# One transformer block with conditioning on one core: a re-ordered set-up and first turn, MLP weight parts subtracted on GpSimd, the embedding in bf16, v evicted by two engines

## The chip, the core and the metric

The kernel runs on one core of a Trainium2 chip. The core has five engines that run their own instruction streams and meet only through semaphores: TensorE (PE in the rows; its weight loads are PEld), VectorE (DVE), ScalarE (ACT), GpSimd (POOL) and SyncE (SP), which here only issues DMA transfers; ScalarE issues some too. SBUF is the working memory of 128 partitions, PSUM the memory that TensorE writes its products into, in banks of 128 x 512 float32 values. The metric is the device time of one execution in microseconds (us).

## What is computed

64 sequences of 64 tokens with 256 features go through one transformer block whose normalisations and gates depend on a vector `c` per sequence, and then through a second conditioned norm with quantised weights. Cut to what matters:

```python
ada = silu(c) @ W_ada + b_ada            # six vectors of 256 per sequence
shift_msa, scale_msa, gate_msa, shift_mlp, scale_mlp, gate_mlp = split(ada, 6)
h = ln(x) * (1 + scale_msa) + shift_msa
x = x + gate_msa * attn(h)               # 16 heads of 16, softmax over 64 tokens, W_qkv, W_proj
h = ln(x) * (1 + scale_mlp) + shift_mlp
x = x + gate_mlp * (gelu(h @ W_fc1 + b_fc1) @ W_fc2 + b_fc2)     # hidden size 1024

cq = clip(round(c * 127 / max|c|), -128, 127) * max|c| / 127     # per sequence
wq = clip(round(w / mean|w|), -1, 1) * mean|w|                   # w: 512 x 256
scale, shift = split(cq @ wq.T + b1, 2)
out = x * rsqrt(mean(x*x) + 1e-6) * rms_weight * (1 + scale) + shift
```

## The kernel before, in words

The 4096 tokens are cut into 8 tiles of 512 tokens (8 sequences). Turn t works on the attention of tile t and the MLP of tile t-1, and on the last norm of tile t-2. Turns 0, 1, 7 and 8 are written out; turns 2 to 6 are one loop body. Each engine's order is written by hand in its own function `body(t, ...)`, with `first_turn` for turn 0 and `last_turn` for turn 8; nothing is scheduled by a program.

Products of float32 accuracy are made of three products of float32r values: every operand is split into a rounded part "hi" (a cast on ScalarE) and the remainder "lo" (a subtraction on VectorE, or from the change on partly on GpSimd), and hi*hi, lo*hi and hi*lo are added in PSUM. So the weights `Wqkv`, `Wp`, `W1` and `W2` are each cast and subtracted once, and so are the activations `hT1` (input of the attention), `oT` (its output; it shares memory with `hT2`, so the rows call its remainder `hT_lo` as well), `hT2` (input of the MLP) and `gT` (after the gelu).

PSUM is used in four places. `lg` is four banks for logits; `gb` is two banks that the ring `gemm` hands out in a fixed order of names, `tb` two banks of the ring `misc`. A name may be filled only when the name two places ahead of it in its ring has been emptied.

A turn with attention goes on TensorE like this: v of both halves of the tile (`v0`, `v1`), keys (`k0`, `k1`), queries (`q0`, `q1`), the transposed input of the MLP (`h2_0`, `h2_1`), logits `s0`, the rest of the second MLP product of the turn before (`fc2_1`), `s1`, eight chunks of the first MLP product (`fc1`) with the transposed row maxima in between (`turn_max`), the transposed input of the next tile (`rows_of_next`: `h1_0`, `h1_1`), the shifted logits `sT0`, part of `fc2_0`, sums and values of the first half of the heads (`first_sums`, `first_values`), `sT1`, those of the second half, the rest of `fc2_0`, and the output projection (`proj0`, `proj1`). VectorE takes the row maxima (`maxima`), ScalarE the exponentials (`probabilities`) and the gelus. The attention output is divided by its sum: ScalarE takes the inverse by a logarithm and an exponential (`inverse`), VectorE refines it by one Newton step and multiplies (`attended`), ScalarE rounds the result and VectorE subtracts (`attended_rest`). Then come the gate (`gated`, rows `hn<-gb,gate`) on VectorE and the residual sum (`x1`) on GpSimd, which `statistics` of the second norm reads. GpSimd also makes `rs` (the inverse deviations), the shifts (`shift_columns`, rows `whole<-hS,mod`), `x_res`, and the gated sums of the MLP.

In the set-up, ahead of turn 0, SyncE loads weights and tile 0 (`x_in`) on its queue, ScalarE the small constants on its own. Turn 0 has no MLP work, so nothing covers its waits; the one-time work stands there: splits of the weights, the modulation vectors (`modulation`), the bias of v taken through the projection (`bv`, then `bp` and `gated_bias`, which SyncE sends to the scratch in HBM for the gates), and the quantised embedding. Of that last, VectorE computes `cq` (eight small steps `link`ed by a semaphore, each waiting for the one before), the mean of |w| (`wst`), the integers of the weights in `Wc`, and TensorE transposes `cq` and sums `wst` in a bank called `aux` of the ring `gemm`.

The places that the change touches, with the lines of the profile:

- ScalarE: L876 (cast of Wqkv, two halves by rows), L929 (`values`: eviction of v1), L955 (rounding of the attention output, inside `second_inverse`), L966 (cast of Wp), L973 and L1032 (casts of W1 and W2), L893 and L897 (evictions of keys and queries).
- VectorE: L1167 (Wqkv_lo), L1174 to L1196 (constants, `cq`), L1188 (sum of |w|), L1207, L1211 and L1224 (`attended`), L1264 (`mlp_weights`: W1_lo in turn 0, W2_lo in turn 1), L1279 (`values`: eviction of v0 in four copies), L1291 (`attended_rest`), L1311 to L1331 (quantised weights), L1352 to L1354 (`embedding`).
- GpSimd: L1548 (`power`), L1555, L1664 (`x_res`), L1691 (x1).
- TensorE: L510 (modulation), L617 (gates), L696 and L698 (aux), L705 (bv), L723 (embedding, float32).

In the loop v0 is evicted by VectorE and v1 by ScalarE, and each engine has the other half's bank free of it.

## Time and profile before

| | |
|---|---|
| runs of the kernel | 466.08, 461.12 and 463.65 us; median 463.65 |
| the profiled execution | 460.53 us, of which the span from first to last instruction is 458.7 us |
| granted TensorE clock, mean over the span | 0.985 of full speed |
| busy: PE, DVE, ACT, POOL | 412.6, 340.8, 263.2, 182.4 us (90, 74, 57 and 40% of the span) |
| the chain that ended last, by engine | PE 63%, DVE 16%, ACT 14%, issue 4% |

The tenths of the page show TensorE at 9 in nearly all of the 40 slices from the sixth on and at 3 to 8 in the first five, that is in the first 57 us. A turn of the loop takes 50.94 us.

The rows of a trace read like this. A row of the timeline is: start in us, duration in us, engine, line of the kernel, operation, tile written <- tiles read, the shapes, xN for N instructions merged (then the duration runs from the first start to the last end), and in brackets how long the engine had been idle before and which instruction's end released it. "SPq" and "ACTq" are the queues of SyncE and ScalarE issuing a DMA. A row of the chain is: start, duration, engine, tile and line; each piece is what the next one waited for.

### The profile page before, as it was taken

What the parts mean: (1) busy time and instruction counts of PE and PEld (TensorE: products, weight loads), DVE (VectorE), ACT (ScalarE), POOL (GpSimd) and SP (SyncE); (2) the same over time, 40 slices, a digit from 0 to 9 for tenths busy, and PEclk for the clock granted to TensorE, in tenths of its full rate; (3) what the DMA queues carried; (4) which work ended last, traced back from release to release, by engine and by line L of the source; (5) the groups of instructions that cost most, each with busy time, mean ns of one, the idle gap of its engine ahead of it and who ended that gap; (6) DMA issues with size and microseconds to landing.
All of it is one profiled execution on the core that took longest, in us unless ns stands there. A gap on an engine that the chain in (4) does not pass through costs nothing.

```text
span 458.7 us, 12890 instructions
## 1 busy us (share of the span) xinstructions
PE 412.6 (90%) x5284; PEld 341.0 (74%) x5284; DVE 340.8 (74%) x657; ACT 263.2 (57%) x438; POOL 182.4 (40%) x162
## 2 busy tenths in 40 slices
PE   3778766999999999999999999999999999979895
PEld 3457554788787788778787878778777878759794
DVE  3967897965689666976687757967688668837995
ACT  1346427683748644883848653883758563872571
POOL 3200424121554247252645157252735157114482
PEclk9999989899999999999999999999999999999898
DMA  8905036420410461017310551018210740068002
GB/s 244 300 4 111 1 102 154 84 59 1 94 47 25 116 142 46 0 39 168 70 46 23 137 118 46 0 55 178 45 46 23 159 95 3 20 138 169 1 24 69
DMA packets 25180, 36.69 MB, mean 80 GB/s; under 512 B 5952, under 2 KB 15616, under 8 KB 24896
## 3 DMA queue, kind: packets, MB, share of 16 engines
q1 hardware_dynamic: 23600, 35.49, 31.7%
q10 hardware_dynamic: 1552, 0.80, 0.7%
q8 instruction: 21, 0.34, 0.3%
q14 instruction: 7, 0.06, 0.0%
HBM read 31.50 MB, written 4.78 MB: 79 GB/s over the span
## 4 chain that ended last, share of the span: by engine, by line
PE 63%; DVE 16%; ACT 14%; issue 4%; DMA 1%; POOL 1%; SPq 0%; POOLq 0%; ACTq 0%; DVEq 0%
PE gb L532 29%; PE tb L532 9%; ACT pT L909 5%; PE gb L562 4%; PE lg L589 4%; PE lg L586 3%; PE lg L532 3%; ACT qk L893 2%; DVE v L1279 2%; PE lg L638 2%; PE gb L638 2%; DVE stage L1207 2%; DMA x_in<-in_x 1%; ACT L1043 1%; PE gb L762 1%
## 5 line engine op out<-in xcount | busy, mean ns | idle before, releaser
L919 ACT ACTIVATE gT_hi<-gb,b1T 128x512 fp32r<-128x512 f32 x56 | 38.6, 689 | 49.3 <-PE gb L532 46.9
L1548 POOL TENSOR_TENSOR rs<-ve,halves 128x4 f32<-128x4 f32 (+1 forms) x17 | 18.8, 1108 | 100.4 <-DVE ve L1093 97.5
L1555 POOL TENSOR_TENSOR whole<-hS,mod 128x512 f32<-128x512 f32 x30 | 36.8, 1247 | 32.2 <-DVE hS L1099 21.1
L532 PE MATMUL gb<-hT_hi,W_hi 128*128 128x512 f32 x112 | 48.1, 429 | 1.1 <-issue 1.0
L532 PE MATMUL gb<-hT_lo,W_hi 128*128 128x512 f32 x112 | 45.3, 404 | 0.0
L532 PE MATMUL gb<-hT_hi,W_lo 128*128 128x512 f32 x112 | 44.8, 400 | 0.0
L1691 POOL TENSOR_TENSOR x<-x_res,hn 128x512 f32<-128x512 f32 x14 | 18.2, 1322 | 65.1 <-DVE hn L1299 65.1
L1242 DVE TENSOR_REDUCE nmax<-lg 128x32 f32<-128x2048 f32 x16 | 36.6, 2286 | 6.4 <-PE lg L589 6.4
L1236 DVE TENSOR_TENSOR gT_lo<-whole,gT_hi 128x512 fp32r<-128x512 f32 x56 | 38.4, 709 | 0.7 <-ACT whole L921 0.7
L921 ACT ACTIVATE whole<-gb,b1T 128x512 f32<-128x512 f32 x56 | 38.2, 681 | 0.0
L1108 DVE TENSOR_TENSOR hT_lo<-whole,hT_hi 128x512 fp32r<-128x512 f32 x30 | 27.4, 953 | 12.2 <-ACT hT_hi L936 12.2
L929 ACT COPY v<-gb 64x256 f32<-64x256 f32 x32 | 11.7, 367 | 41.2 <-PE gb L532 40.9
L909 ACT ACTIVATE pT<-lg 128x2048 f32<-128x2048 f32 x16 | 30.1, 1882 | 9.1 <-PE lg L586 9.0
L1603 POOL TENSOR_TENSOR xo<-xo,vec 128x512 f32<-128x512 f32 x14 | 21.6, 1543 | 34.5 <-DVE xo L1270 34.5
L562 PE MATMUL tb<-W_hi,gT_hi 128*128 128x256 f32 x112 | 33.6, 300 | 0.0
L532 PE MATMUL gb<-hT_hi,Wqkv_hi 128*128 128x512 f32 x64 | 27.0, 422 | 6.8 <-DVE v L1279 2.7
L532 PE MATMUL tb<-W_hi,gT_hi 128*128 128x256 f32 x112 | 32.1, 286 | 0.0
L586 PEld LDWEIGHTS lg<-qk 32*128 32x128 f32 x1024 | 31.4, 187 | 0.3
L532 PE MATMUL tb<-W_lo,gT_hi 128*128 128x256 f32 x112 | 31.4, 281 | 0.0
L532 PE MATMUL tb<-W_hi,gT_lo 128*128 128x256 f32 x112 | 31.4, 281 | 0.0
L562 PE MATMUL tb<-W_lo,gT_hi 128*128 128x256 f32 x112 | 31.4, 280 | 0.0
L562 PE MATMUL tb<-W_hi,gT_lo 128*128 128x256 f32 x112 | 31.3, 280 | 0.0
(207 smaller groups left out, 1258.3 us busy)
## 6 DMA issues: line engine op xcount, KB each, us to landing
vec<-scr SPq DMA_DIRECT2D x14, 768.0 KB, 8.4
gate<-scr SPq DMA_DIRECT2D x16, 512.0 KB, 6.4
x_in<-in_x SPq DMA_DIRECT2D x7, 512.0 KB, 3.6
out_rows<-xo SPq DMA_DIRECT2D x14, 256.0 KB, 2.2
vec<-in_w_fc SPq DMA_DIRECT2D x2, 1024.0 KB, 9.6
qk<-scr SPq DMA_DIRECT2D x2, 768.0 KB, 13.7
stage<-in_w_qkv SPq DMA_DIRECT2D x1, 768.0 KB, 8.5
qk<-in_w_ada SPq DMA_DIRECT2D x1, 512.0 KB, 5.6
```

The source lines that it names most:

```text
L532: last = mm(dst, stationary(a, k), moving(b, k), start=(k == 0 and n == 0), stop=(k == chunks - 1 and n == len(PAIRS_HI_LO) - 1))
L562: last = mm(bank[:, s * D:(s + 1) * D], src[a][:, k, tok:tok + P], w[b][:, k, 0:D], start=(k == 0 and s == 0 and n == 0), stop=(k == chunk ...
L586: last = mm(lg[:, i, tk], both, qall[strip, c, tk], start=False, stop=True, skip_group_check=True)
L909: nc.scalar.activation(pT[:, c * NI:(c + 1) * NI, :], lg[:], ACT.Exp).then_inc(*logit.signal_emptied(f"sT{c}", t))
L919: nc.scalar.activation(gT[0][:, j, :], gemm.bank(n, t)[:], ACT.Gelu_apprx_tanh, bias=b1T[:, j:j + 1])
L921: nc.scalar.activation(whole[:, j % WHOLE, :], gemm.bank(n, t)[:], ACT.Gelu_apprx_tanh, bias=b1T[:, j:j + 1]).then_inc(*gemm.signal_emptie ...
L1108: v.tensor_tensor(dst[1][:, c, :], hw[:, c, :], dst[0][:, c, :], ALU.subtract).then_inc(ready, 1)
L1236: v.tensor_tensor(gT[1][:, j, :], whole[:, j % WHOLE, :], gT[0][:, j, :], ALU.subtract).then_inc(g_ready, 1)
L1242: v.tensor_reduce(nmax[:, c, :, :], lg[:].rearrange("p i (b m) -> p i b m", b=NB), AX.X, ALU.max, negate=True).then_inc(*logit.signal_empt ...
L1548: g.tensor_tensor(dst, src, halves[:, 0:src.shape[1]], ALU.pow).then_inc(ready, 1)
L1555: g.tensor_tensor(hw[:, c, :].rearrange("p (b n) -> p b n", b=NB), hS[:, c, :].rearrange("p (b n) -> p b n", b=NB), mod[:, c, :].unsqueeze ...
L1603: g.tensor_tensor(xo[:, s, :], xo[:, s, :], vec2[:, s, 2, :], ALU.add).then_inc(y_ready, 1)
```

## The change

The diff has these parts.

1. Set-up. `x_in` is issued by ScalarE as its first transfer and no longer third on SyncE's queue. The transposed weights `w1T` of the embedding (512 KB) leave the set-up; they are loaded in turn 0 after the second modulation, into `Wada2`. Wqkv is cast and subtracted in three pieces by columns (keys, queries, values), and TensorE starts the keys when the first piece and the first half of `hT1` are there (`columns_by_chunk`). The product `bv` moves ahead of turn 0, behind the gates in the bank `lg`. `cq` is computed in `xo`.
2. Turn 0. The order of the products becomes k0, q0, k1, s0, q1, s1, max0, v0, sT0, max1, v1; `aux` leaves the ring. VectorE does maxima and parts of both halves one after the other; the statistics of the next tile follow at once. ScalarE evicts v0, casts W1 between q0 and k1 and between k1 and q1, and casts W2 at the end of the turn. `rows_of_next` comes ahead of the second sums. The remainder of the next tile's input comes ahead of `gated`.
3. W1_lo and W2_lo move from VectorE to GpSimd (`weight_remainder`, two subtractions of 128 x 1024 each), W1 in turn 0 ahead of the next tile's `rs`, W2 in turn 1 ahead of `x_res`. W2 is loaded in turn 0, when W1_lo is done.
4. The embedding moves into turn 1: `magnitudes` after the statistics, `quantised` after the second `parts` (where the subtraction of W2 was), `embedding` ahead of the next tile's columns; its integers are written as bf16 (`Wq`, `cqT`) and TensorE multiplies those. `aux` and `emb` are names of the ring `misc` in turn 1.
5. Every turn: v0 and v1 are each evicted half by VectorE (`lower_values`, partitions 0 to 63 of the bank) and half by ScalarE (`upper_values`). The second copy of VectorE waits for ScalarE's, and its end frees the bank.
6. Every turn: ScalarE rounds the first half of the attention output (`attended_rounded(0)`) ahead of `second_inverse`, and VectorE subtracts it ahead of the second `attended`.
7. SyncE sends the second half of the vectors of tile 0's last norm only when turn 1's attention output is ready (`oT_ready`).

The core of the diff:

```diff
+QKV_COLS = (slice(D, 2 * D), slice(0, D), slice(2 * D, 3 * D))
@@ SyncE
-            sp.dma_start(x_in[:], x_v[0]).then_inc(x_in_ready, 16)
-            sp.dma_start(Wc, w1T).then_inc(quant_in, 16)
@@ ScalarE
+            nc.scalar.dma_start(x_in[:], x_v[0]).then_inc(x_in_ready, 16)
...
+                def upper_values(n):
+
+                    act.wait_ge(*gemm.filled(n, t))
+                    for j in range(PAR):
+                        last = nc.scalar.copy(value_to(n, 1, j), value_from(n, t, 1, j))
+                    last.then_inc(upper_values_out, 1)
...
+                    probabilities(1)
+                    attended_rounded(0)
                     second_inverse()
+                    attended_rounded(1)
@@ VectorE
+                def lower_values(n):
+
+                    dve.wait_ge(*gemm.filled(n, t))
+                    v.tensor_copy(value_to(n, 0, 0), value_from(n, t, 0, 0))
+                    dve.wait_ge(upper_values_out, (t - 1) * 2 + int(n[1]) + 1)
+                    v.tensor_copy(value_to(n, 0, 1), value_from(n, t, 0, 1)
+                                  ).then_inc(*gemm.signal_emptied(n, t))
...
-                    attended()
-                    attended_rest()
+                    for c in range(KC):
+                        attended(c)
+                        attended_rest(c)
@@ GpSimd
+            def weight_remainder(splits, hi, ready):
+
+                for k, (src, w) in enumerate(splits):
+                    pool.wait_ge(hi, k + 1)
+                    g.tensor_tensor(w[1], src, w[0], ALU.subtract).then_inc(ready, 1)
...
                 if attn and not mlp:
+                    weight_remainder(mlp_splits[0:KC], w1_hi, w1_ready)
                     next_rstd(t)
+                    next_columns(t)
+                if attn and not late and mlp:
+                    weight_remainder(mlp_splits[KC:], w2_hi, w2_ready)
                 if attn:
                     wait(pool, x1_ready, t * 2)
```

Where instructions stand on an engine is shown in the following pieces of its order: line, operation, tile written <- tiles read, shape, xN for N in a row.

VectorE in the set-up, behind the columns of tile 0, before (`vec` is `tok_vec`, the gates from the conditioning; `x_res<-bqk` the bias of v spread out; `cst` the first step of `cq`):

```order
L1167 TENSOR_TENSOR Wqkv_lo<-stage,Wqkv_hi 128x768 x2
L1108 TENSOR_TENSOR hT_lo<-whole,hT_hi 128x512 x2
L1172 TENSOR_TENSOR bk_s<-bqk,par_s 128x4
L1174 COPY x_res<-bqk 128x256
L1179 TENSOR_TENSOR vec<-lg,pT 64x512
L1183 CAST sel<-pT 128x128
L1185 CAST idb<-idn 128x128
L1188 TENSOR_REDUCE wst<-x 128x1
L1190 TENSOR_REDUCE cst<-pT 64x1
```

and of the change (`x_res<-vec,bp` is the gated bias):

```order
L1180 TENSOR_TENSOR Wqkv_lo<-stage,Wqkv_hi 128x2x256
L1229 TENSOR_TENSOR bk_s<-bqk,par_s 128x4
L1231 COPY x_res<-bqk 128x256
L1163 TENSOR_TENSOR hT_lo<-whole,hT_hi 128x512
L1180 TENSOR_TENSOR Wqkv_lo<-stage,Wqkv_hi 128x2x256
L1163 TENSOR_TENSOR hT_lo<-whole,hT_hi 128x512
L1239 TENSOR_TENSOR vec<-lg,pT 64x512
L1242 TENSOR_TENSOR bp<-lg,bp 128x256
L1243 TENSOR_TENSOR x_res<-vec,bp 64x256
L1180 TENSOR_TENSOR Wqkv_lo<-stage,Wqkv_hi 128x2x256
L1247 CAST sel<-pT 128x128
L1249 CAST idb<-idn 128x128
```

The sum of |w| (L1188) is gone from here; `bp` and the gated bias, which stood behind the second maxima, and the third piece of Wqkv_lo stand ahead of the steps of `cq`, which follow in both.

GpSimd in turns 0 and 1 (`rs` is the inverse deviations of a norm, `whole` a shift, L1664 is `x_res`, `x` is x1), before:

```order
L1555 TENSOR_TENSOR whole<-hS,mod 128x512 x2
L1548 TENSOR_TENSOR rs<-ve,halves 128x4
L1664 TENSOR_TENSOR x_res<-x_in,gate 128x1024
L1555 TENSOR_TENSOR whole<-hS,mod 128x512 x2
L1691 TENSOR_TENSOR x<-x_res,hn 128x512 x2
L1548 TENSOR_TENSOR rs<-ve,halves 128x4
L1573 TENSOR_TENSOR nm<-nm,rs 128x4
L1555 TENSOR_TENSOR whole<-hS,mod 128x512 x2
L1664 TENSOR_TENSOR x_res<-x_two,gate 128x1024
```

and of the change:

```order
L1630 TENSOR_TENSOR whole<-hS,mod 128x512 x2
L1647 TENSOR_TENSOR W_lo<-vec,W_hi 128x1024 x2
L1623 TENSOR_TENSOR rs<-ve,halves 128x4
L1630 TENSOR_TENSOR whole<-hS,mod 128x512 x2
L1749 TENSOR_TENSOR x_res<-x_in,gate 128x1024
L1775 TENSOR_TENSOR x<-x_res,hn 128x512 x2
L1623 TENSOR_TENSOR rs<-ve,halves 128x4
L1654 TENSOR_TENSOR nm<-nm,rs 128x4
L1630 TENSOR_TENSOR whole<-hS,mod 128x512 x2
L1647 TENSOR_TENSOR W_lo<-vec,W_hi 128x1024 x2
L1749 TENSOR_TENSOR x_res<-x_two,gate 128x1024
```

Two subtractions of 128 x 1024 stand new in each of the two turns, and `x_res` of turn 0 comes after the shifts and no longer ahead of them.

VectorE at the end of a turn of the loop (`stage` is the attention output and its inverse, L1207 and L1268 the Newton step), before:

```order
L1207 SCALAR_TENSOR_TENSOR stage<-stage 128x512
L1211 SCALAR_TENSOR_TENSOR stage<-gb,stage 128x512
L1224 TENSOR_TENSOR stage<-lg,stage 128x512
L1207 SCALAR_TENSOR_TENSOR stage<-stage 128x512
L1211 SCALAR_TENSOR_TENSOR stage<-lg,stage 128x512
L1291 TENSOR_TENSOR hT_lo<-stage,hT_hi 128x512 x2
```

and of the change:

```order
L1268 SCALAR_TENSOR_TENSOR stage<-stage 128x512
L1272 SCALAR_TENSOR_TENSOR stage<-gb,stage 128x512
L1356 TENSOR_TENSOR hT_lo<-stage,hT_hi 128x512
L1287 TENSOR_TENSOR stage<-lg,stage 128x512
L1268 SCALAR_TENSOR_TENSOR stage<-stage 128x512
L1272 SCALAR_TENSOR_TENSOR stage<-lg,stage 128x512
L1356 TENSOR_TENSOR hT_lo<-stage,hT_hi 128x512
```

The first subtraction moved ahead of the second half's three steps.

## Rows read from the trace of the kernel before

**Rows 1.** Busy by stretch: us, PE, PEld, DVE, ACT, POOL (instructions), PEclk, DMA, GB/s.

```profile
0.00:61.48 61.48, 39.25 (x556) 30.12 (x556) 45.31 (x100) 22.97 (x31) 15.66 (x15) 1.00 0.42 123
61.48:112.65 51.17, 46.48 (x600) 37.14 (x600) 39.41 (x79) 32.25 (x46) 9.84 (x8) 0.93 0.38 90
163.59:214.53 50.94, 49.37 (x648) 40.66 (x648) 38.10 (x75) 31.81 (x52) 23.08 (x20) 1.00 0.31 73
63.00:66.00 3.00, 2.86 (x14) 2.57 (x13) 2.96 (x6) 0.04 (x1) 0.00 (x0) 0.50 0.43 68
```

**Rows 2.** Chain of waits, set-up and turn 0: start, us, engine, tile, line.

```profile
1.91 6.37 DMA x_in<-in_x
35.75 1.73 PE lg L586 x64
58.46 2.98 DVE hT_lo L1108 x2
```

**Rows 3.** Timeline of VectorE, set-up and turn 0.

```profile
19.26 0.68 DVE L1108 TENSOR_TENSOR hT_lo<-whole,hT_hi 128x512 fp32r<-128x512 f32 x1
24.57 0.28 DVE L1196 TENSOR_SCALAR pT<-pT 64x256 f32<-64x256 f32 x1
32.76 2.29 DVE L1242 TENSOR_REDUCE nmax<-lg 128x32 f32<-128x2048 f32 x1 [2.79 <-PE lg L589]
```

**Rows 4.** Timeline of VectorE beside GpSimd, three places.

```profile
46.27 2.54 POOL L1664 TENSOR_TENSOR x_res<-x_in,gate 128x1024 f32<-128x1024 f32 x1 [1.70 <-DMA gate<-scr]
46.51 0.68 DVE L1215 TENSOR_TENSOR stage<-gb,stage 128x512 f32<-128x512 f32 x1
47.23 2.14 DVE L1207 SCALAR_TENSOR_TENSOR stage<-stage 128x512 f32<-128x512 f32 x1
...
59.17 1.71 POOL L1691 TENSOR_TENSOR x<-x_res,hn 128x512 f32<-128x512 f32 x1
59.69 1.74 DVE L1108 TENSOR_TENSOR hT_lo<-whole,hT_hi 128x512 fp32r<-128x512 f32 x1
...
221.54 1.30 POOL L1564 TENSOR_TENSOR pT<-pT,vec 128x512 f32<-128x512 f32 x1
221.59 1.41 DVE L1125 TENSOR_SCALAR hn<-x,mv,rs 128x256 f32<-128x256 f32 x1
```

**Rows 5.** Timeline, turn 0: exponentials, sums, a weight cast.

```profile
42.78 1.88 ACT L909 ACTIVATE pT<-lg 128x2048 f32<-128x2048 f32 x1
44.71 1.06 PE L638 MATMUL lg<-pT,ones 128*32 128x512 f32 x8 [0.97 <-ACT pT L909]
56.87 1.04 ACT L973 CAST W_hi<-vec 128x1024 fp32r<-128x1024 f32 x1
```

**Rows 6.** Timeline, turn 1: first MLP product, W2_lo.

```profile
79.71 0.54 PE L532 MATMUL gb<-hT_hi,W_hi 128*128 128x512 f32 x1 [1.02 <-issue]
83.39 2.35 DVE L1264 TENSOR_TENSOR W_lo<-vec,W_hi 128x1024 fp32r<-128x1024 f32 x2
```

**Rows 7.** Timeline, a loop turn from v to the logits.

```profile
216.27 1.73 DVE L1279 COPY v<-gb 64x256 f32<-64x256 f32 x4 [1.08 <-PE gb L532]
217.71 1.50 ACT L929 COPY v<-gb 64x256 f32<-64x256 f32 x4 [5.47 <-PE gb L532]
218.06 0.50 PE L532 MATMUL gb<-hT_hi,Wqkv_hi 128*128 128x512 f32 x1 [0.39 <-DVE v L1279]
222.47 1.08 ACT L871 ACTIVATE hn<-x,nm,rs 128x256 f32<-128x256 f32 x2
225.66 0.36 PE L589 MATMUL lg<-qk 32*64 32x128 f32 x7
```

**Rows 8.** Timeline, end of a loop turn: projection, ScalarE's last two steps.

```profile
211.37 0.36 PE L562 MATMUL gb<-Wp_hi,hT_hi 128*128 128x256 f32 x1 [0.43 <-DVE hT_lo L1291]
261.62 0.62 ACT L955 CAST hT_hi<-stage 128x512 fp32r<-128x512 f32 x1 [1.79 <-DVE stage L1211]
262.14 1.04 ACT L1055 COPY xo<-x 128x1024 f32<-128x1024 f32 x1
```

More of the change, by code:

```diff
@@ L490, in body @@
                     if isinstance(u, int) and u == 0:
-                        sp.wait_ge(w_ready, W_SPLITS)
+                        sp.wait_ge(w2_ready, KC)
                     for h in range(2):
+                        if isinstance(u, int) and u == 0 and h == 1:
+                            sp.wait_ge(oT_ready, 2 * KC)
                         sp.dma_start(vec2[h * SEQ:(h + 1) * SEQ, :, :, :],
@@ L618, in _ @@
                               start=(k == 0), stop=(k == KC - 1))
+            pe.wait_ge(proj_weights_in, 16)
+            pe.wait_ge(prep, PREP_BV)
+            for k in range(KC):
+                last = mm(lg[:, 2, 0:D], bvr[:, k, :], Wp32[:, k, :], start=(k == 0), stop=(k == KC - 1))
             last.then_inc(prep_pe, 1)
@@ new lines, in columns_by_chunk @@
+                def columns_by_chunk(name, col):
+                    wait(pe, *gemm.free(name, t))
+                    for k in range(KC):
+                        pe.wait_ge(hT1_ready, k + 1)
+                        for n, (a, b) in enumerate(PAIRS_HI_LO):
+                            last = mm(gemm.bank(name, t)[:], Wqkv[a][:, k, col:col + P], hT1[b][:, k, :],
+                                      start=(k == 0 and n == 0), stop=(k == KC - 1 and n == len(PAIRS_HI_LO) - 1))
+                    last.then_inc(*gemm.signal_filled(name, t))
@@ L796, in body @@
                     if isinstance(t, int) and t == 1:
-                        pe.wait_ge(prep, PREP_EMB)
+                        pe.wait_ge(prep, PREP_MOD2)
                     logits("s0", t)
+                if attn and not late:
+                    quantised_transposed()
                 if late and attn:
@@ L815, in body @@
                     fc1(fc1_names[5:8], t)
+                if attn and not late:
+                    embedded()
                 if more:
@@ L874, in _ @@
             act.wait_ge(weights_in, 16)
-            for k in range(KC):
-                nc.scalar.copy(Wqkv[0][:, k, :], Wqkv32[:, k, :]).then_inc(w_hi, 1)
+            for cols in QKV_COLS:
+                nc.scalar.copy(Wqkv[0][:, :, cols], Wqkv32[:, :, cols]).then_inc(w_hi, 1)
             for k in range(KC):
@@ L1028, in body @@
                     rounded(hT2[0], hw2, hw2_ready, u * KC, hT2_hi)
-                if mlp and attn and not late:
-                    act.wait_ge(fc2_weights_in, 16)
-                    for src, (hi, _) in mlp_splits[KC:]:
-                        nc.scalar.copy(hi, src).then_inc(w_hi, 1)
                 if mlp:
@@ L1102, in columns, with remainder @@
                                     ).then_inc(*ring.signal_emptied(n, turn))
-            def remainder(tile, dst, his, hw, ready):
-                for c in range(KC):
+            def remainder(tile, dst, his, hw, ready, chunks=range(KC)):
+                for c in chunks:
                     dve.wait_ge(his, tile * KC + c + 1)
@@ L1133, in columns_of_next, with columns_of_next_rest @@
                 columns(misc, ("h1_0", "h1_1"), turn, mod1)
-            def columns_of_next_rest(turn):
-                remainder(turn + 1, hT1, hT1_hi, hw1, hT1_ready)
+            def columns_of_next_rest(turn, chunks=range(KC)):
+                remainder(turn + 1, hT1, hT1_hi, hw1, hT1_ready, chunks)
             dve.wait_ge(prep_act, 1)
@@ L1485, in body @@
                 if attn and not late:
-                    embedding()
+                    magnitudes()
                 if mlp:
@@ L1523, in body @@
                     rest(fc1_names[4:5])
+                if attn and not late:
+                    embedding()
                 if more:
```

291 lines of the change are left out of this document (160 added, 131 removed).

## Prediction

> **What bounds the kernel now.** I read three views in this order. Busy time by stretch first [rows 1]: a loop turn (163.59 to 214.53) takes 50.94 us with TensorE busy for 49.37, so a loop turn can gain only the little that TensorE waits. Set-up and turn 0 take 61.48 us with TensorE busy for 39.25, and turn 1 takes 51.17 us; part of that ran at half clock (the stretch 63 to 66 shows 0.50). So the large sum lies ahead of 61.48. The chain of waits tells what TensorE waits for there [rows 2]: `x_in`, which lands at 1.91 + 6.37 = 8.28, then mostly VectorE, down to the remainder of the next tile's input, which ends at 61.44 and releases v of turn 1 at 61.48. Third, VectorE's timeline beside GpSimd's [rows 4], since the change gives GpSimd four long subtractions. A VectorE step that takes 0.68 alone [rows 3] takes 1.74 beside a GpSimd addition; a Newton step took 2.14 and ended at 49.37, when `x_res` (46.27 + 2.54 = 48.81) was over; a scaling took 1.41 beside a product of 1.30. The step at 46.51, which reads PSUM, took its 0.68 in the midst of `x_res`. So VectorE steps with SBUF operands alone wait for the end of GpSimd's running instruction, those with a PSUM operand don't; and in the pair at 59 us the two engines take turns (GpSimd's addition was held to 1.71 by VectorE's first subtraction, VectorE's second one by that addition).
>
> The Trainium skill, "GPSIMD Engine Reference", section Key points, says the same as a rule: GpSimd shares its SBUF interfaces with VectorE and contends with instructions that have two SBUF inputs or run in a two-port mode. It speaks against moving the weight remainders to GpSimd; the rows above agree, and the waits below are worked out from them. Without it turn 0 would come out 0.8 shorter and turn 1 2.4 shorter.
>
> **Set-up and turn 0.** `x_in` was third in SyncE's queue, issued at 1.91 [rows 2]; first in ScalarE's it can come less than 1.9 us sooner, and it shares the transfer engines with the weights it overtook: I take 0.7, bounds 0 and 1.9. VectorE's last subtraction of tile 0's input then ends at 19.26 + 0.68 - 0.7 = 19.25, plus 0.6 for the two small constants now ahead of it: X = 19.85. The first keys overlap with this, so TensorE starts as early as before.
>
> From X on, in steps of VectorE by their widths (0.68 for 512 columns): gates 0.7, `bp` 0.45, gated bias 0.45, third piece of Wqkv_lo 0.65, two casts 0.5, and the steps of `cq` 2.0, the last of 0.28 [rows 3] beginning at X + 4.45. Meanwhile keys and queries are evicted on ScalarE by X + 3.1, and the cast of half of W1 (1.04 [rows 5]) ends at X + 4.15; GpSimd begins its subtraction, 2.4 long like `x_res`, some 0.2 us ahead of that last step of `cq` and holds it until about X + 6.8. The first maxima (2.29 [rows 3]) end at X + 9.4, their parts at X + 10.3, the second maxima at X + 12.6 = 32.5. Before, they ended at 32.76 + 2.29 = 35.05: **2.5 us gained**. The gain is the sum of |w| and the wait for `aux`, which stood between these steps; the hold pays part of it back. Bounds: unheld 31.7; with both of GpSimd's pieces in the way (it starts one step sooner) 34.9.
>
> From the second maxima to v of turn 1 it took 61.48 - 35.05 = 26.4. Of the change: shifted logits 2.1 (0.4 for the maxima rows and 1.73 [rows 2]), exponentials 1.9, sums 1.1, shifted logits 2.1, exponentials 1.9, sums 1.1 [rows 5], inverse 1.25 (two passes of 0.62, the width of [rows 8]), then three VectorE steps of 0.7 with a short hold: 14.2. Then `x_res` (2.5 [rows 4]), which now follows the shifts, holds the remainder of the next input until about 16; three remainders of 0.65 to 17.8 (2.98 [rows 2] before, behind the gate), second modulation 0.95, first gate 0.7: 19.3. The evictions of v, the statistics, Wp and the modulation on TensorE lie beside this; if they did not, each would cost 1 to 2 us. v of turn 1 starts at 32.5 + 19.3 = 51.8, **9.7 us sooner**. Bounds: 54.2 (7.3 sooner) with both holds in the first stretch; 48.5 (13 sooner) without holds in either stretch and `x_in` a further 1.2 sooner.
>
> **Turn 1.** Before, the first MLP product started 79.71 - 61.48 = 18.2 after v [rows 6]. A loop turn's first logits start 225.66 - 214.53 = 11.1 after v [rows 7], the change's 10.9 (below). The maxima end 1.2 + 2.3 later, at 14.4. GpSimd has done the MLP input's shifts by 13.1 and starts W2_lo, two pieces of 2.4; VectorE's two remainders of that input take turns with them and end at 13.1 + 2 x (2.4 + 0.6) = 19.1, 0.9 later than before. `x_res` then holds the parts of the first maxima, and `quantised` (some 3.1 by my count: three passes of about 0.7 and five small steps with their links) takes the place of W2_lo on VectorE (2.35 [rows 6]). So the remainders after the gelu, which free the buffers of chunks 4 and 5, come some 1.4 late, and `embedding` holds `h1_1` 0.8 longer: the shifted logits are 3.1 later, less 0.5 at the projection. Turn 1: **2.5 to 2.6 us longer**. Bounds: 1 shorter, if VectorE gets both remainders in at once (then the half clock's 1.5 is saved too), 3.5 longer.
>
> The embedding's product, now in bf16, and the remainder of W1 on VectorE go from turn 0; the count above has no room for either. Transfers: W1 is behind 512 KB less; W2, w1T and the vectors are issued with a turn of cover. SyncE's new wait on `oT_ready` stands ahead of the next turn's MLP vectors and gates, which are needed 7 us into that turn or later.
>
> **Turns 2 to 7.** v0 took VectorE 1.73, 0.43 a copy, and TensorE waited 0.39 for it [rows 7]. Now ScalarE's two copies (1.50 / 4 = 0.37 each) run beside VectorE's first; VectorE's second waits for them and ends 1.25 after v0 is there, ahead of TensorE. But v1 takes VectorE the same 1.25, so the statistics start 0.9 later, and ScalarE's normalisation (222.47 before) starts where it did; the evictions of the queries are behind it. Of 0.55 at the keys 0.25 is left at the logits. At the end, the first remainder no longer waits for ScalarE's rounding at 261.62 [rows 8] but is done in the gap before the second half's steps: the 0.43 that TensorE waited for it [rows 8] goes, with its start-up 0.52, and 12 products of the first half cover the second remainder. Sum 0.77 a turn, six turns: **4.6 us sooner**. Bounds 0.2 and 1.07 a turn: 1.2 and 6.4. Turn 8 is unchanged.
>
> **Sum.** -9.7 + 2.5 - 4.6 = -11.8, on the profiled execution's 460.53: 448.7. That execution lies 3.1 below the median of the runs (463.65) and under their lowest; I go half of that way up: 450.5.
>
> **Rivals.**
> (a) GpSimd never holds VectorE at a bad place: 13 sooner, 1 shorter, 5 in the loop: 19, about 443. For it: the start of W1_lo and the last step of `cq` are 0.2 us apart. Against it: `x_res` alone held a Newton step for 1.4 [rows 4].
> (b) GpSimd holds VectorE at every place, and in the loop the later statistics eat the gain at v: -7.3 + 3.5 - 1.2 = -5, about 457. For it: the alternation at 59 us [rows 4], ScalarE's normalisation in front of the queries [rows 7].
> (c) Slower than before: v0's bank now waits for ScalarE, whose last step of a turn, the copy of x1 at 262.14 to 263.18 [rows 8], waits for the stores of the output. It ends 4.0 us before v0 is there (216.27 + 50.94 = 267.2). If stores landed over 4 us later than now, each further us would be paid in turns 3 to 7; beyond 6.4 later the 11.8 are gone, and at 8 the time is some 470. Nothing in the stores changed.
> (d) Nothing comes of it: half clock returns, in stretches like that of 63 to 66 (1.5 each), in turn 0's remaining waits, on top of (b): 460 to 463.
>
> By the skill's "DMA: Bandwidth & Descriptors", section Issuing engines are not separate DMA queues, another issuing engine saves only issue time; that is the 1.9 taken as the bound, and no run so far shows how two queues share.
>
> **Chances.** Forecast (447 to 454) 0.50, (a) 0.18, (b) 0.22, (c) 0.03, (d) 0.07. A run of this kernel can tell about 1%, 4.6 us, from no change: so faster 0.90, same 0.07, slower 0.03. Range 443 to 458: it takes in (a) and (b) down to the bounds of the terms.
>
> **What would show it.** Right: v of turn 1 near 52; the last step of `cq` or the parts of the first maxima stretched beside W1_lo; the first MLP product of turn 1 about 19 after v; loop turns of 50.2; no idle time at the projection's start. Wrong: a loop turn above 50.7 (the statistics pay all back), v of turn 1 later than 54, TensorE waiting for ScalarE's copies of v, or for W1 between the queries and the second keys.

## The result, and the profile after

The changed kernel takes 449.4 us (median of four runs, 447.53 to 450.18) where the kernel before took 464.25 beside it: a ratio of 0.967, with a 95% interval of 0.9615 to 0.9725. The forecast was 450.5 us with a range of 443 to 458, so the time came out 1.1 us under it. The profiled execution of the changed kernel took 447.53 us, of which its span is 445.7; that of before had 458.7, so 13.0 us went.

Where they went is read by cutting both spans at the first product of v in each turn:

| stretch | before | after | difference | forecast |
|---|---|---|---|---|
| start to v of turn 1 | 61.48 | 50.89 | -10.6 | -9.7 |
| turn 1 | 51.17 | 53.67 | +2.5 | +2.5 |
| a loop turn (mean of turns 2 to 6) | 50.96 | 49.92 | -1.04, five times: -5.2 | -0.77, six times: -4.6, with turn 7 |
| turn 7, up to the end of its projection (the MLP's second product of turn 8 follows) | 52.10 | 52.09 | 0.0 | (above) |
| the rest | 39.14 | 39.44 | +0.3 | 0 |

Busy time by stretch of the kernel after, to be set beside [rows 1]. Columns: stretch, us, then busy time of PE, PEld, DVE, ACT, POOL (instructions), granted TensorE clock, DMA share, GB/s.

```profile
0.00:50.89 50.89, 35.65 (x549) 28.57 (x549) 40.39 (x90) 26.19 (x38) 16.97 (x16) 1.00 0.58 169
50.89:104.56 53.67, 46.72 (x606) 36.82 (x607) 43.66 (x82) 30.21 (x44) 17.90 (x12) 0.94 0.24 53
154.48:204.35 49.87, 49.02 (x649) 40.40 (x649) 38.35 (x75) 32.11 (x52) 23.06 (x20) 1.00 0.30 73
70.00:73.00 3.00, 3.00 (x7) 2.40 (x8) 2.90 (x5) 0.14 (x1) 2.06 (x1) 0.50 0.00 0
```

A loop turn is now 49.87 us with TensorE busy for 49.02: 0.85 idle where [rows 1] had 1.57. Turn 1 still has a stretch at half clock (0.50, its lower level of 1.2 GHz), behind a wait of 3.48 us.

The chain of waits of set-up and turn 0 (start, us, engine, tile, line), to be set beside [rows 2]:

```profile
1.19 5.78 DMA qk<-in_w_ada
7.11 3.66 PE lg L523 x16
...
25.36 2.39 DVE nparts L1316
...
28.42 2.21 DVE nmax L1305
...
43.70 2.86 DVE stage L1268
```

`x_in` has left the chain. It lands in 4.3 us from 0.76, and the first thing waited for is now the weight of the conditioning, then TensorE's modulation. After that two pieces stand out, a cast of 32 columns (L1316) and a Newton step (L1268), thirteen and four times as long as their like. The timelines of VectorE and of GpSimd in turns 0 and 1 show why; beside them stand [rows 3, 4, 6].

```profile
23.02 4.69 POOL L1647 TENSOR_TENSOR W_lo<-vec,W_hi 128x1024 fp32r<-128x1024 f32 x2 [7.83 <-ACT W_hi L1011]
23.04 2.29 DVE L1305 TENSOR_REDUCE nmax<-lg 128x32 f32<-128x2048 f32 x1 [0.93 <-PE lg L602]
25.36 2.38 DVE L1316 CAST nparts<-nmax 128x32 bf16<-128x32 f32 x1
...
30.65 0.18 DVE L1316 CAST nparts<-nmax 128x32 bf16<-128x32 f32 x1
...
43.62 2.38 POOL L1749 TENSOR_TENSOR x_res<-x_in,gate 128x1024 f32<-128x1024 f32 x1
43.70 2.85 DVE L1268 SCALAR_TENSOR_TENSOR stage<-stage 128x512 f32<-128x512 f32 x1
...
64.17 5.10 POOL L1647 TENSOR_TENSOR W_lo<-vec,W_hi 128x1024 fp32r<-128x1024 f32 x2
65.10 4.72 DVE L1163 TENSOR_TENSOR hT_lo<-whole,hT_hi 128x512 fp32r<-128x512 f32 x2
69.92 0.77 PE L545 MATMUL gb<-hT_hi,W_hi 128*128 128x512 f32 x1 [3.48 <-issue]
```

The first cast takes 2.38 and ends at 27.74, with W1_lo (23.02 + 4.69 = 27.71); its twin five microseconds later takes 0.18. The Newton step ends 0.55 after `x_res`, that is, its own 0.69 starts when `x_res` is nearly over. In turn 1 two remainders that take 1.3 together when alone take 4.72 beside W2_lo, and the first MLP product starts at 69.92, 19.03 after v. The trace writes "issue" there, but its operand is the remainder that ended at 69.82.

In the loop, the changed eviction of v (beside it stand [rows 7]):

```profile
156.21 0.42 DVE L1343 COPY v<-gb 64x256 f32<-64x256 f32 x1 [1.08 <-PE gb L545]
156.22 0.75 ACT L976 COPY v<-gb 64x256 f32<-64x256 f32 x2 [3.40 <-PE gb L545]
157.00 0.42 DVE L1345 COPY v<-gb 64x256 f32<-64x256 f32 x1 [0.37 <-ACT v L976]
...
165.26 1.21 PE L602 MATMUL lg<-qk 32*64 32x128 f32 x64
```

v0 is out 1.21 after it is there (1.73 before). The first logits start 10.78 after v, where [rows 7] give 11.13. At the end of a turn no product of the projection waits any more, where [rows 8] had 0.43.

### The profile page after: what moved, and what is told of

It is laid out like the page before. It is cut to its first block, busy times and chain, and to the rows that moved or that the text cites. A ratio compares the mean times of both kernels' runs of the same rounds, so it can differ in the third digit from the quotient of the medians.

```text
span 445.7 us, 12880 instructions
## 1 busy us (share of the span) xinstructions
PE 407.8 (92%) x5282; PEld 338.3 (76%) x5282; DVE 341.5 (77%) x650; ACT 266.1 (60%) x443; POOL 192.0 (43%) x166
## 4 chain that ended last, share of the span: by engine, by line
PE 63%; DVE 15%; ACT 13%; issue 4%; POOL 2%; DMA 1%; POOLq 0%; ACTq 0%; DVEq 0%; SPq 0%
PE gb L545 21%; PE tb L545 9%; ACT pT L949 6%; PE tb L575 5%; PE lg L599 4%; PE lg L602 4%; PE gb L575 4%; PE lg L545 3%; DVE st L1137 3%; DVE nmax L1305 2%; PE lg L656 2%; PE gb L656 2%; PE gb L530 2%; POOL rs L1623 2%; PE lg L664 1%
## 5 line engine op out<-in xcount | busy, mean ns | idle before, releaser
L1775 POOL TENSOR_TENSOR x<-x_res,hn 128x512 f32<-128x512 f32 x14 | 17.8, 1296 | 63.1 <-DVE hn L1364 63.1
L1163 DVE TENSOR_TENSOR hT_lo<-whole,hT_hi 128x512 fp32r<-128x512 f32 x30 | 30.2, 1039 | 11.9 <-ACT hT_hi L983 11.8
L545 PEld LDWEIGHTS gb<-hT_hi,W_hi 128*128 128x128 f32 x112 | 21.6, 192 | 15.8 <-ACT whole L961 6.8
L599 PE MATMUL lg<-qk 32*128 32x64 f32 x1024 | 30.8, 267 | 0.1
## 6 DMA issues: line engine op xcount, KB each, us to landing
vec<-in_w_fc SPq DMA_DIRECT2D x2, 1024.0 KB, 12.6
```

What stands on the lines that cost most here:

```text
L545: last = mm(dst, stationary(a, k), moving(b, k), start=(k == 0 and n == 0), stop=(k == chunks - 1 and n == len(PAIRS_HI_LO) - 1))
L599: last = mm(lg[:, i, tk], both, qall[strip, c, tk], start=False, stop=True, skip_group_check=True)
L1163: v.tensor_tensor(dst[1][:, c, :], hw[:, c, :], dst[0][:, c, :], ALU.subtract).then_inc(ready, 1)
```

## The experiments

"v of turn 1" and the lengths of turns are read from one profile of each kernel, as in the table above. Two profiles of the changed kernel have v of turn 1 at 50.89 and 49.56: the set-up shifts by some 0.4 us with the landing of the first transfers, and one hold in turn 0 was 1.0 shorter in the second (k11 below). So places in turn 0 are also given from the start of the first maxima, or from X, the end of VectorE's last subtraction of tile 0's input.

### The loop: one part at a time

**k1_round_only.** The kernel before with part 6 alone.

```diff
                     probabilities(1)
+                    attended_rounded(0)
                     second_inverse()
+                    attended_rounded(1)
@@ VectorE
-                    attended()
-                    attended_rest()
+                    for c in range(KC):
+                        attended(c)
+                        attended_rest(c)
```

> The kernel before with part 6 of the change alone, in turns 1 to 7 (the first half of the attention output is rounded and subtracted ahead of the second half's steps). Theory: TensorE no longer waits 0.43 us at the projection, a loop turn goes from 50.94 to 50.3 (0.5 to 0.7 sooner); turn 7 gains nothing, because TensorE comes late there by a stall of 1.58 in the midst of its values; with 5 loop turns and turn 1 the time falls by 3 to 4 us, to about 460. Rival: the early rounding delays ScalarE's logarithm of the second half and the gain stays under 0.2 a turn, 1 us in all.

457.73 us against 462.14, ratio 0.9886 (0.985 to 0.9922). The loop turn is 50.32, that is -0.64; turn 1 is -0.63; turn 7 is 52.04, against 52.10. So the part is worth 0.64 a turn, half again the 0.43 that TensorE was seen to wait.

**k2_v_only.** The kernel before with part 5 alone (`lower_values` and `upper_values` in place of `values`).

> The kernel before with part 5 alone (v0 and v1 each evicted half by VectorE, half by ScalarE). Theory: first logits 0.3 us sooner in a turn (10.85 after v and not 11.15), loop turn 50.65, time 1.5 to 2 us less. Rival, the one of the prediction: the statistics of the second norm start later behind the second eviction and eat it; loop turn 50.9, no difference in time.

459.42 against 462.14, ratio 0.9954 (0.9919 to 0.9989). The loop turn is 50.60, that is -0.36. The rival falls: the later statistics eat at most a part. Turn 1 alone is longer, 52.20: in this profile its first 5.4 us ran at half clock and its first logits start 13.26 after v, where the kernel before has 12.41; whether that belongs to the kernel, one profile can't tell. With k1, 0.64 + 0.36 = 1.0, which is what the changed kernel's loop turn shows (1.04): the two parts add up.

### Turn 0: the bank, the input, the gate

**k8_aux_late.** The kernel before, with the bank `aux` and VectorE's steps on it behind `s1` and the second maxima.

```diff
-{0: ["k0", "q0", "aux", "k1", "q1", "bv",
+{0: ["k0", "q0", "k1", "q1", "aux", "bv",
```

> The kernel before with the bank aux (sum of |w| and transposed cq) and VectorE's steps on it moved behind s1 in turn 0; all else as before. Theory: s1 waited for the bank that aux held, through k1 and q1; without it s1 starts at about 27.9 (when the first maxima are done) and not at 31.46, v of turn 1 comes 2.5 to 3.5 us sooner, near 58.5, and the time is 3 us less. Rival: VectorE's chain further on (the statistics, the waits beside x_res) sets the end of turn 0 whenever s1 comes, and v of turn 1 stays within 0.7 of 61.5.

460.49 against 462.14, ratio 0.9955 (0.9917 to 0.9993). From the first to the second maxima it takes 4.91 and no longer 7.46, but from the first maxima to v of turn 1 it is 35.40, against 36.18: of 2.5 us gained, 0.8 arrive. v of turn 1 comes at 62.05, so the theory (58.5) falls and the rival, VectorE's chain further on, stands. The reason stands on VectorE's timeline of this kernel:

```profile
31.56 2.29 DVE L1241 TENSOR_REDUCE nmax<-lg 128x32 f32<-128x2048 f32 x1 [1.73 <-PE lg L589]
...
37.06 1.72 DVE L1278 COPY v<-gb 64x256 f32<-64x256 f32 x4
...
40.55 0.68 DVE L1329 TENSOR_SCALAR x<-x 128x1024 f32<-128x1024 f32 x1
41.27 0.69 DVE L1330 TENSOR_SCALAR x<-x 128x1024 f32<-128x1024 f32 x1
42.00 1.41 DVE L1081 BATCH_NORM_STATS2 st<-x_two 128x6 f32<-128x256 f32 x4
...
45.16 1.38 DVE L1124 TENSOR_SCALAR hn<-x_two,mv,rs 128x256 f32<-128x256 f32 x4 [1.14 <-POOL rs L1547]
...
47.06 0.68 DVE L1214 TENSOR_TENSOR stage<-gb,stage 128x512 f32<-128x512 f32 x1
```

From 33.8 to 47.06 VectorE idles for only 2.3 us (1.16 ahead of 39.94, 1.14 ahead of 45.16): the quantised weights, the eviction of v0, the statistics and the scaling of the next tile all stand ahead of the first step of the attention's division (47.06). In the changed kernel that step starts 14.4 after the first maxima, here 20.4. An earlier `s1` alone changes little, then. The rows point to the work that left VectorE's queue ahead of that step (the embedding's passes, the eviction of v0) as what shortens turn 0; no run takes away that work alone.

**k6_x_in_third.** The changed kernel with `x_in` back in SyncE's queue, third.

> The changed kernel with x_in as third transfer on SyncE's queue again. By the prediction's term v of turn 1 comes 0.7 us later (51.6). By the trace of the changed kernel, where x_in lands at 5.1 and no longer at 8.3 and the modulation on TensorE has become what is late, the columns of tile 0 start 15 and not 11.9, some of it filled by the split of Wqkv: v of turn 1 2 to 3 us later, near 53.3.

v of turn 1 comes at 53.56, 2.67 later than in the changed kernel (4.0 later than in its second profile). `x_in` lands at 8.10, and the columns of tile 0 start at 14.15 instead of 11.87; X comes at 19.76, 2.3 later. So this part is worth far more at v of turn 1 than the 0.7 of the prediction. Yet the median is 448.66, ratio 0.9666 (0.9594 to 0.9737), the same as the changed kernel's. Its profiled span is only 1.3 longer, because its end, from the second MLP product of turn 8 on, had one stretch at half clock less than in the changed kernel (37.98 us against 39.44). Whether that is a habit of this kernel or chance, one profile can't tell: that the 2.7 us reach the end is not shown.

**k12_gate_first.** The changed kernel with the gate of turn 0 ahead of the next input's remainder, as before.

```diff
                     attended(1)
-                    columns_of_next_rest(t, range(0, 1))
                     attended_rest(1)
-                    columns_of_next_rest(t, range(1, KC))
+                    gated()
+                    columns_of_next_rest(t)
```

> The changed kernel with turn 0's gate ahead of the remainder of the next tile's input again, as it stood before. Theory: v of turn 1 waits for the two subtractions behind the gate and comes 1.1 to 2.5 us later (52.0 to 53.4), which is what this part of the new order was worth. Rival: the projection, now 0.7 earlier, makes up for it, and v of turn 1 stays within 0.5 of 50.9.

452.69 against 448.09 of the changed kernel on the same chip, ratios 0.9776 (0.973 to 0.9822) and 0.9697. v of turn 1 comes at 53.66: 2.8 later than in the first profile, 4.1 later than in the second, and beyond the forecast's 53.4. From the end of the second maxima to v it takes 23.14, where the changed kernel's two profiles have 20.27 and 20.33: 2.8 us are this part's. The medians lie 4.6 apart; k12's profile also has a mean granted clock of 0.975, k11's 0.986. The remainders stand beside GpSimd's sum x1 again:

```profile
50.13 2.93 POOL L1774 TENSOR_TENSOR x<-x_res,hn 128x512 f32<-128x512 f32 x2 [4.62 <-DVE hn L1364]
50.53 3.07 DVE L1163 TENSOR_TENSOR hT_lo<-whole,hT_hi 128x512 fp32r<-128x512 f32 x2
```

3.07 for two, as in the kernel before [rows 2, 4]. The new place saves twice: the gate is no longer ahead of them, and neither is x1 beside them.

### GpSimd's long subtractions

**k5_quarters.** The changed kernel with W1_lo, W2_lo and `x_res` of turns 0 and 1 cut into instructions of 128x256.

```diff
-                    g.tensor_tensor(w[1], src, w[0], ALU.subtract).then_inc(ready, 1)
+                    for d, x, y in pieces:
+                        last = g.tensor_tensor(d, x, y, ALU.subtract)
+                    last.then_inc(ready, 1)
```

> The changed kernel with each piece of W1_lo, W2_lo and x_res (turns 0 and 1) cut into four GpSimd instructions of 128x256. Theory: VectorE waits for the end of GpSimd's running instruction, so a wait gets shorter with the instruction: the cast held 2.38 takes under 0.9, the Newton step held 2.85 under 1.4, the two remainders of turn 1 (4.64) about 2.6; v of turn 1 comes 2 us sooner and the first MLP product of turn 1 starts 17 after v. Rival: GpSimd keeps its access over a run of instructions, and the waits stay what they are.

445.45 us, ratio 0.9615 (0.9551 to 0.9678). Timeline of VectorE, and the first MLP product on TensorE:

```profile
25.05 0.38 DVE L1316 CAST nparts<-nmax 128x32 bf16<-128x32 f32 x1
25.47 0.66 DVE L1318 TENSOR_TENSOR nmax<-nmax,nparts 128x32 f32<-128x32 f32 x1
...
43.05 1.20 DVE L1268 SCALAR_TENSOR_TENSOR stage<-stage 128x512 f32<-128x512 f32 x1
...
63.66 2.17 DVE L1163 TENSOR_TENSOR hT_lo<-whole,hT_hi 128x512 fp32r<-128x512 f32 x2
65.93 0.73 PE L545 MATMUL gb<-hT_hi,W_hi 128*128 128x512 f32 x1 [0.92 <-issue]
```

Each wait shrinks with the instruction that is waited for: 2.38 to 0.38, 2.85 to 1.20, 4.72 to 2.17. The small steps now wait one after the other (0.66 each), but for a shorter piece. The first MLP product starts 16.48 after v, and turn 1 takes 51.65. The rival, access kept over a run of instructions, falls. v of turn 1 comes at 49.45, 1.4 sooner than in the first profile of the changed kernel and 0.1 sooner than in the second, where 2 was forecast.

**k3_gps_late.** The changed kernel with W1_lo behind the next tile's `rs` and W2_lo behind `x_res`.

> The changed kernel with GpSimd's W1_lo behind the next tile's rs (it started at 23.02, now about 34.5) and W2_lo behind x_res of turn 1. Theory: GpSimd's long steps hold VectorE; without W1_lo the cast of the first maxima's parts takes 0.2 and not 2.38, the second maxima start when s1 is there (27.2 and not 28.3), v of turn 1 comes 1.1 sooner, near 49.8, unless W1_lo now holds the steps at 35 to 39; in turn 1 the two remainders of the MLP's input end at about 16.5 after v and not 19.0, and turn 1 takes 51 and not 53.7. Time 3 to 4 us under the changed kernel. Rival: x_res, now in W2_lo's place, holds the same remainders, and turn 1 stays above 53.

447.73, ratio 0.9667 (0.9601 to 0.9733): no better. The cast takes 0.19 and the second maxima start 3.63 after the first. But W1_lo meets the scaling of the next tile, and in turn 1 `x_res` and then W2_lo hold the same two remainders:

```profile
32.95 4.75 POOL L1647 TENSOR_TENSOR W_lo<-vec,W_hi 128x1024 fp32r<-128x1024 f32 x2
33.01 5.48 DVE L1187 TENSOR_SCALAR hn<-x_two,mv,rs 128x256 f32<-128x256 f32 x4 [0.55 <-POOL rs L1623]
...
63.82 2.35 POOL L1747 TENSOR_TENSOR x_res<-x_two,gate 128x1024 f32<-128x1024 f32 x1
66.13 5.56 POOL L1647 TENSOR_TENSOR W_lo<-vec,W_hi 128x1024 fp32r<-128x1024 f32 x2
64.75 4.72 DVE L1163 TENSOR_TENSOR hT_lo<-whole,hT_hi 128x512 fp32r<-128x512 f32 x2
```

The first MLP product starts 19.03 after v, to the hundredth as in the changed kernel. The rival stands for turn 1: the first remainder waits for the running instruction, the second for the next one, whichever they are. And four scalings that take 1.38 elsewhere took 5.48.

**k4_on_vector.** The changed kernel with both subtractions on VectorE: W1_lo behind Wp_lo, W2_lo ahead of the quantised weights.

> The changed kernel with W1_lo and W2_lo on VectorE: W1_lo behind Wp_lo in turn 0, W2_lo ahead of the quantised weights in turn 1. Theory: turn 0 as without holds (v of turn 1 about 49.8 to 50.2); in turn 1 the first MLP product starts about 16.5 after v, but VectorE's remainders behind the gelu come 2.35 later, so turn 1 stays at 53 to 54. That is, GpSimd's holds cost as much as they save. Rival: VectorE has idle time to cover W2_lo in turn 1, and turn 1 falls to 51; then the move to GpSimd was a loss.

445.06, ratio 0.9589 (0.9526 to 0.9653). v of turn 1 comes at 48.79, a us sooner than the theory said, and this although TensorE ran at a granted clock of 0.55 from 45 to 49 and 0.60 from 49 to 53, where the changed kernel had 1.00. In turn 1 the two remainders take 2.58 (beside `x_res` alone), and the turn takes 52.98, between the theory (53 to 54) and its rival (51). But its first 3.4 us fell into that half clock:

```profile
60.97 1.21 PE L602 MATMUL lg<-qk 32*64 32x128 f32 x64
```

The first logits start 12.18 after v, in the changed kernel 10.76, and the first MLP product 18.31 after it (forecast 16.5). Without these 1.4 us the turn would take about 51.6 (an estimate from these two starts), as with the quarters. So this run doesn't decide between the theory and its rival. The profiled execution alone isn't better (span 444.3, with a stall of 2.41 in turn 7, against 445.7 and 444.1 of the changed kernel's two); the median is. On this kernel, keeping the two subtractions on VectorE is at least as good as moving them to GpSimd.

**k11_after_again.** The changed kernel once more, beside k9, k10 and k12.

> The changed kernel itself once more, beside the kernels of this call, so that they can be compared with it on one chip: 449 us, v of turn 1 near 50.9, turn 1 53.7, loop turns 49.9; the stall in turn 7 between 1.5 and 2.4 us, as in the kernels run so far.

448.09, ratio 0.9697 (0.9661 to 0.9734). In its profile the held cast took 1.34 and not 2.38. In k9, which is the same up to turn 7, the hold falls elsewhere:

```profile
21.59 2.39 POOL L1649 TENSOR_TENSOR W_lo<-vec,W_hi 128x1024 fp32r<-128x1024 f32 x1 [6.46 <-ACT W_hi L1013]
21.77 2.35 DVE L1260 TENSOR_SCALAR xo<-xo 64x256 f32<-64x256 f32 x1
24.22 2.34 POOL L1649 TENSOR_TENSOR W_lo<-vec,W_hi 128x1024 fp32r<-128x1024 f32 x1 [0.23 <-ACT W_hi L1015]
24.16 2.29 DVE L1307 TENSOR_REDUCE nmax<-lg 128x32 f32<-128x2048 f32 x1
```

There W1 landed early enough for ScalarE not to wait. The first piece begins 0.18 ahead of the last step of `cq` (L1260) and holds it for 2.35, where it takes 0.28 unheld. The second piece lies wholly under the maxima, which read PSUM and are not held, and the cast behind them takes 0.19. k6, k7 and k12 show the same (2.35, 2.35 and 2.36). In the profile of the result ScalarE had waited 1.26 for W1 to land, in k11 0.21. So the hold is in each of these six profiles, 1.2 to 2.2 long; which step it meets depends on that landing.

### Turn 7: the stall of TensorE

In turn 7 TensorE stands still in the middle of the second half's values, without any semaphore to wait for. This happens in the kernel before (first row) as after (second row), and the loop turns don't show it:

```profile
412.98 0.76 PE L646 MATMUL lg<-pT,v 128*32 128x64 f32 x38 [1.58 <-issue]
```

```profile
399.62 0.75 PE L664 MATMUL lg<-pT,v 128*32 128x64 f32 x36 [1.82 <-issue]
```

**k7_code_shift.** The changed kernel with 42 idle products in the set-up (84 in the trace: 5366 matmuls and not 5282).

```diff
             pe.wait_ge(prep, PREP_SIL)
+            for _ in range(42):
+                mm(lg[0:2, 3, 0:2], wst[:, 0:2], wst[:, 0:2], start=True, stop=True)
```

> The changed kernel with 42 idle products of 2 columns on TensorE in the set-up, where it waits for weights anyway, so that all of TensorE's later instructions lie further on in its code. Theory: the 1.82 us in which TensorE stands still in the midst of turn 7's values is a wait for code, since a packet of instructions is in transfer in that stretch; it goes from there, and turn 7 up to the MLP's second product gets the 0.7 to 1.0 that the loop turns gained (51.1 to 51.4 and not 52.1); or it shows up at another place of a written-out turn. Rival: the stall belongs to the data (a semaphore that the trace does not show); it stays at the same product, and turn 7 stays at 52.1.

453.61, ratio 0.981 (0.9737 to 0.9882); turn 7 takes 56.47. The values of turn 7 run through; TensorE stands still elsewhere:

```profile
98.45 0.32 PE L666 MATMUL gb<-pT,v 128*32 128x64 f32 x7 [1.52 <-issue]
406.22 0.37 PE L575 MATMUL tb<-W_hi,gT_lo 128*128 128x256 f32 x1 [3.99 <-issue]
```

The stall of turn 7 came behind 28 of 64 values; now it comes behind the other 36 values and 8 products more, 44 further on. 44 + 84 = 128: the place moved by what was put in, up to a period of 128 products. Counted through the whole trace, 4950 products lie ahead of the stall of turn 7 in all the other profiles, of the kernel before as of the changed one, and 5078 in this one. And the packets of the trace fit: in every profile one packet of 16 KB on the instruction queue ends 1.2 to 1.7 us ahead of the end of this stall (in the result it takes 1.28 from 396.89, and the stall ends at 399.62). So the stall is a wait for code, tied to the place in the code and not to data. The Trainium skill, "Runtime: NRT & Kernel Launch", section Instruction fetch mechanics, says that code comes in blocks of 256 instructions and that crossing one is mostly hidden. The period agrees (a product is a weight load and a matmul); the cost here was 1.5 to 4.0 us where it wasn't hidden. Turn 7 takes 56.47 by the longer stall and by 6.8 us at half clock around it.

**k9_vectors_held.** The changed kernel with 2.3 MB of turn 7's transfers held until its attention output is ready.

> The changed kernel with the transfers of turn 7 held: the second half of the vectors of the last norm and the vectors of the last tile (2.3 MB, which keep the 16 transfer engines busy from 392 to 408) are issued only when turn 7's attention output is ready. Theory: TensorE's stall in turn 7's values is a packet of code that has to queue behind those transfers; with empty queues it lands in time, the stall falls from 1.82 to under 0.5, and turn 7 up to the MLP's second product takes 50.3 to 50.8 and not 52.1; turn 8 may give up to 1 us back, because GpSimd gets its vectors later. Rival: a fetch of code takes its 1.5 to 2.4 us whatever else is in transfer, and the stall stays above 1.3.

449.54, ratio 0.9719 (0.9677 to 0.9762). The stall is 1.79, unchanged, with the transfer engines nearly empty (share, the last column but one):

```profile
397.00:398.00 1.00, 1.00 (x36) 0.54 (x28) 0.69 (x1) 0.38 (x2) 0.00 (x0) 1.00 0.25 38
398.00:399.00 1.00, 0.00 (x1) 0.00 (x0) 0.07 (x1) 0.86 (x2) 0.00 (x0) 1.00 0.02 1
```

The theory falls as far as this stall goes. The packet starts at 397.08 and takes 1.29, as long as in the result (1.28), and the stall runs from 398.00 to 399.80: the packet isn't slow, it starts late. In the other profiles it starts 0.5 to 1.4 ahead of the stall of turn 7, in k7 1.2 after TensorE had stopped (403.41 and 402.22), which makes that stall twice as long. What sets its start stays open. GpSimd waited until 408.92 for its vectors, and turns 7 and 8 together became 1.5 to 1.7 longer than in the two profiles of the changed kernel.

**k10_short_steps.** W1_lo on VectorE, W2_lo and `x_res` in quarters, and the held transfers of k9.

> The changed kernel with W1_lo on VectorE behind Wp_lo, W2_lo and x_res of turns 0 and 1 on GpSimd in steps of 128x256, and the transfers of turn 7 held as above. Theory: v of turn 1 at 47.5 to 48.5 (48.8 with W1_lo moved alone, less half a step of hold), turn 1 51.6 as with the quarters, loop turns 49.9, turn 7 50.3 to 50.8: 6 to 8 us under the changed kernel, near 442. Rival: each gain is given back at half clock or by the held vectors, and it is no better than the quarters alone (445).

446.44, ratio 0.9659 (0.9625 to 0.9693), beside 0.9697 for the changed kernel: 1.7 us, no more than the intervals allow for. Turn 1 is 51.63, as with the quarters alone; v of turn 1 is at 49.39 (forecast 47.5 to 48.5), 25.7 after the first maxima against 26.9 in k11, and the held transfers gave some 2 us back in turn 8. The rival stands. Of the kernels run, k4 and k5 are the fastest, 2.6 to 4.3 us under the changed kernel's two medians, though not timed beside it.

## Why the prediction was right, step by step

**Where the time lay.** Right: the large sum came from ahead of v of turn 1, and a loop turn gained only what TensorE had waited, and a little more. (In the page's tenths of the kernel before, TensorE is below 9 up to the seventh slice, that is 80 us, and not only in the first five; turn 1 lies there.)

**Set-up and turn 0, -9.7 forecast, -10.6 measured.** The sum held in part by luck, because two of its terms were off in opposite directions. X, with the two constants, was forecast at 19.85 and came at 17.46. The term that was mis-sized is `x_in`, "I take 0.7, bounds 0 and 1.9": k6 puts it at 2.3 at X and 2.7 at v of turn 1. It was issued only 1.15 sooner (0.76 and 1.91) but landed 3.1 sooner; besides the engine that issues it, its place changed, from third to first. The time from the second maxima's end to v was forecast at 19.3 and is 50.89 - 30.61 = 20.3. There the hold by `x_res` fell on the Newton step, two steps earlier than assumed, ahead of the projection and not only ahead of the remainder. Two of the prediction's sums slip a little: 6.8 and 2.29 make X + 9.1 and not X + 9.4, and 17.8, 0.95 and 0.7 make 19.45 and not 19.3. The explanation of the first stretch was too narrow: the sum of |w| and the wait for `aux` were named as the gain at the second maxima, and k8 shows that taking `aux` out alone brings 0.8 of 2.5 to the end. What counts, by the rows of k8, is the work that left VectorE's queue as far as the division. Tried by themselves were `x_in` (2.7), the gate's place (2.8, k12) and `aux` (0.8); some 4 of the 10.6 us were in no run alone.

**GpSimd's hold of W1_lo.** It was forecast on the last step of `cq`, until X + 6.8, with GpSimd beginning 0.2 us ahead of it. Where W1 landed in time it is just there: in k9 GpSimd begins 0.18 ahead of that step, which ends at 24.12, X + 6.7, and the second maxima end at X + 12.7 (forecast 12.6). In the profile of the result W1 was late, for which the sum had no term, though a wait for W1 stood among the signs of wrong: `cq` was over by 22.10, before GpSimd began at 23.02, and the cast of the first parts was held instead, for 2.2, the other place that the prediction named. That VectorE steps with SBUF operands alone wait for the end of GpSimd's running instruction is shown by k5 for the steps measured there (subtractions, casts, the Newton step); that steps which read PSUM don't is shown by k9's maxima. The Trainium skill, "SBUF — State Buffer", section Who interferes with whom, says of VectorE's two-port modes that whoever issues first keeps the shared ports for the whole instruction, and that instructions with two SBUF inputs contend as well; the rows agree.

**Turn 1, +2.5 forecast and measured.** The first MLP product was forecast 19.1 after v and came 19.03 after it, by the alternation with W2_lo that was worked out; k5 confirms the mechanism (16.48). The rest of the sum holds too: the shifted logits start 36.41 after v and not 33.35, 3.1 later as forecast, and the projection 2.55 later. That turn 1 would be 2.4 shorter without the holds is borne out as far as the runs go: with shorter holds (k5) it is 2.0 shorter. In k4, where VectorE does the work itself, it is 0.7 shorter, with half clock at its start.

**The loop, -4.6 forecast, -5.2 measured.** Mechanism right, sizes low: the early rounding brings 0.64 and not 0.52 (k1), the split of v 0.36 and not 0.25 (k2). And it is five turns and not six. In turn 7 the rounding brings nothing (k1: 52.04), because TensorE reaches the values late by its stall and so never waits for VectorE there. The changed kernel's stall happened to be 0.24 longer than that of before, which took more than half of the 0.42 that the split brings (k2: 51.68).

**Rivals.** Of (a) and (b), the holds of (b) are real: W1_lo's is in every profile in which GpSimd subtracts it whole at that place. But in the first stretch only one of the two pieces is in the way, where (b) took the bound with both. (b)'s loop falls by k2. (c) didn't come up: TensorE doesn't wait for ScalarE's copies of v. (d), half clock in turn 0's waits, is not in the profile of the result, whose turn 1 has a mean clock of 0.94 where [rows 1] have 0.93; in k4 it did come (0.55 from 45 to 49). One sign of "wrong" did come: ScalarE waited 1.26 for W1 between the queries and the second keys, and `s1` on TensorE 1.46 behind that; the held cast kept VectorE from needing `s1` sooner.

## What to carry to other kernels

Work that is moved from VectorE to GpSimd is not gone: beside it VectorE waited here for whole GpSimd instructions, so cut long ones into pieces, or lay them under VectorE steps that read PSUM. Price the move of a step by the queue that it leaves as far as the next step that others wait for, not by the one wait that it removes: an earlier product in front of a full queue brings little. A gain in every turn of a loop need not reach the written-out turns, where another stall may already cover it.

## What was not expected of the hardware

- TensorE stands still for 1.5 to 4.0 us for code at some places of written-out turns; with 84 products put in, the place moved by a period of 128. Emptying the transfer engines didn't shorten it. In the looped turns, where the same code runs again, no such stall is seen, and the trace of the result has no packet of code between 155 and 354 us.
- A cast of 32 columns that takes 0.18 us alone took 2.38 beside a GpSimd subtraction, and four scalings of 1.38 took 5.48 beside two such (k3): the wait has the size of the other engine's instruction, not of one's own.
- Transfers at the start of the kernel are worth more than they look: 3.1 us sooner in landing (`x_in`, k6) gave 2.7 us at v of turn 1, 45 us later, though the end of the span kept only 1.3 of it and the medians don't show it.
